# Edge network's first layer in turned form, and the codes of the slots in a PSUM bank

**Profiler page.** One profiled execution on the slowest core, in us unless ns is written; L12 is line 12 of the kernel. 1 busy time (PEld: TensorE's weight loads), 2 busy tenths in 40 slices (PEclk: granted clock), 3 DMA queues, 4 the chain that ended last, 5 costly groups with the idle time before them and its releaser, 6 DMA issues.

```text
span 1834.1 us, 28285 instructions
## 1 busy us (share of the span) xinstructions
PE 1414.2 (77%) x9006; PEld 1119.6 (61%) x9006; DVE 1241.9 (68%) x2997; ACT 838.9 (46%) x1931; POOL 1292.3 (70%) x1211
## 2 busy tenths in 40 slices
PE   3799886567666578888877777877788887779993
PEld 1466555456555456767766666756777776657772
DVE  6999872247657856666667656975676666678883
ACT  0233334456465434444433223434565556566662
POOL 6888776578878877777357777727777567777732
PEclk9899986788798789999979889988898889889997
DMA  1222234667576347787756565855355354334431
GB/s 47 56 63 63 61 70 108 190 190 233 146 211 180 99 107 169 176 184 164 173 150 186 160 172 165 236 156 151 94 146 134 93 146 110 86 96 132 133 117 47
DMA packets 446076, 247.55 MB, mean 135 GB/s; under 512 B 363261, under 2 KB 391228, under 8 KB 445780
## 3 DMA queue, kind: packets, MB, share of 16 engines
q1 hardware_dynamic: 408168, 214.47, 42.8%
q0 software_dynamic: 37760, 31.26, 7.2%
HBM read 155.46 MB, written 91.69 MB: 135 GB/s over the span
## 4 chain that ended last, share of the span: by engine, by line
PE 37%; POOL 20%; issue 10%; ACT 7%; DVE 7%; DMA 1%; POOLq 0%; ACTq 0%; DVEq 0%; SPq 0%
POOL p_cio L2402 13%; POOL p_xs L2411 6%; PE bank_e L1399 5%; PE bank_fl L1388 4%; PE bank_e L1262 4%; PE bank_e L1239 3%; PE bank_d L1262 3%; PE bank_d L1277 2%; PE bank_d L1288 2%; PE bank_e L1492 2%; PE bank_e L1536 2%; PE bank_d L1250 2%; PE bank_e L1453 1%; PE bank_e L1424 1%; PE bank_e L1437 1%
## 5 line engine op out<-in xcount | busy, mean ns | idle before, releaser
L2402 POOL DMA_INDIRECT p_cio<-table_c,row_u x196 | 235.3, 1201 | 82.0 <-issue 59.4
L2411 POOL DMA_INDIRECT p_xs<-table_x,p_code_x x196 | 205.4, 1048 | 111.1 <-issue 57.3
L2473 POOL DMA_INDIRECT out_dram<-p_res,out_u x198 | 203.7, 1029 | 110.7 <-issue 61.8
L522 POOL DMA_INDIRECT p_own<-in_x_dram,p_dst_u x198 | 234.9, 1187 | 64.4 <-issue 60.0
L2411 POOL DMA_INDIRECT p_xs<-table_h,p_code_c x196 | 204.2, 1042 | 99.0 <-issue 59.4
L2411 POOL DMA_INDIRECT p_xs<-in_x_dram,src_u x196 | 203.7, 1039 | 59.7 <-issue 59.7
L620 PE MATMUL bank<-p_hot_hi,p_hot_lo 128*128 128x392 f16 x784 | 153.4, 346 | 20.9 <-DVE p_hot_hi L965 20.4
L620 PEld LDWEIGHTS bank<-p_hot_hi,p_hot_lo 128*128 128x128 f16 x784 | 76.9, 101 | 90.0 <-DVE p_hot_hi L965 34.9
L1262 PE MATMUL bank_d<-gW,p_h1T 128*128 128x128 f32 x784 | 113.4, 292 | 2.7 <-DVE p_h L2084 2.6
L1262 PEld LDWEIGHTS bank_d<-gW,p_h1T 128*128 128x128 f32 x784 | 107.2, 208 | 4.8 <-issue 4.1
L1288 PE MATMUL bank_d<-p_hsT,gW 128*128 128x512 f32 x196 | 103.6, 610 | 4.0 <-ACT p_hsT L1616 4.0
(11 more groups left out here) (383 smaller groups left out, 3836.0 us busy)
## 6 DMA issues: line engine op xcount, KB each, us to landing
p_seg<-seg_d SPq DMA_DIRECT2D x72, 512.0 KB, 5.3
p_xin<-in_x_dram SPq DMA_DIRECT2D x97, 256.0 KB, 3.0
out_dram<-p_ot SPq DMA_DIRECT2D x97, 256.0 KB, 2.1
p_res<-in_edge_attr_dram SPq DMA_DIRECT2D x24, 512.0 KB
p_res<-dst_rows SPq DMA_DIRECT2D x24, 512.0 KB, 6.4
seg_d<-p_seg SPq DMA_DIRECT2D x24, 512.0 KB, 6.4
table_h<-p_res SPq DMA_DIRECT2D x48, 256.0 KB, 5.8
table_x<-p_res SPq DMA_DIRECT2D x48, 256.0 KB, 2.6
```

Source lines behind the costliest of these rows:

```text
L522: pool.indirect_dma_start(own[:, o % VO, t * D:(t + 1) * D], None, x, bass.IndirectOffsetOnAxis(ap=dst_u[:, n:n + 1], axis=0), bounds_chec ...
L2402: pool.indirect_dma_start(cio[:, n, :], None, table_c, bass.IndirectOffsetOnAxis(ap=row_u[:, n:n + 1], axis=0), bounds_check=last_c, oob_i ...
L2411: pool.indirect_dma_start(xs[:, g % VG, t * D:(t + 1) * D], None, table, bass.IndirectOffsetOnAxis(ap=rows[:, n:n + 1], axis=0), bounds_ch ...
L2473: pool.indirect_dma_start(out, bass.IndirectOffsetOnAxis(ap=out_u[:, n:n + 1], axis=0), res[:, n, :], None, bounds_check=last_node, oob_is ...
```

**Timings so far.**

| what | value |
|---|---|
| median of three runs | 1841.42 us (1834.07 to 1841.65) |
| profiled execution, its own time | 1835.7 us |
| its span in the profile | 1834.1 us |
| busy share of the span | PE 77%, PE weight load 61%, VectorE (DVE) 68%, ScalarE (ACT) 46%, GpSimd (POOL) 70% |
| chain that ended last, by engine | PE 37%, POOL 20%, issue 10%, ACT 7%, DVE 7% |
| same chain, its longest line | POOL p_cio L2402, 13% |
| stretch 400 to 500 us | PE 68.17 us busy, DVE 66.65, ACT 52.46, POOL 80.20, granted clock 0.82 |
| stretch 700 to 800 us | PE 88.58 us busy, DVE 65.12, ACT 48.20, POOL 76.85, granted clock 1.00 |

**Computes.**

```python
def ssp(x): return softplus(x) - log(2)
# layer 0: normalise, two graph convolutions
h = relu(layernorm(x))
for W, b in ((W1, b1), (W2, b2)):                     # degrees: histograms of src and dst
    hs = h * rsqrt(out_deg)
    agg = segment_sum(hs[src] * (src != dst), dst) + hs
    h = leaky_relu((agg * rsqrt(in_deg)) @ W + b)
x = x + h
# layer 1: edge network, weighted mean of messages
h = relu(layernorm(x))
w = ssp(edge_attr_128 @ W1 + b1)                     # 25,000 x 128 -> 25,000 x 64
w = ssp(w @ W2 + b2)
m = h[src] * (w * edge_attr_64)
s = segment_sum(m, dst) / maximum(count(dst), 1)
out = x + ssp(ssp(s @ W3 + b3) @ W4 + b4)
```

**Change tried.** The edge features of even and of odd slots are turned in two halves, both through bank e0. The first layer then has the weights as the stationary operand, 64 columns, and writes its result in turned form: even slots on partitions 0 to 63 of the bank, odd slots on 64 to 127, with the bias added the other way round. So the second layer takes that result as it is; its transposes (`step_wt`) and the copy behind them (`step_wtc`) are gone, and so are `w1T` and the use of bank fl for turning. Bank fl holds instead a copy of `dst_f` in its first 196 columns and, behind it, the low and high parts of the codes of two batches; the three comparisons that make `seg`, `hot_lo` and `hot_hi` read these from PSUM, where they read `dst_f`, `lo_c` and `hi_c` in SBUF before. Stages A, C and D are as they were.

```diff
-            w1, wst, w1T, rows = carve(W), carve(2, J, D), carve(W), carve(2, OCT)
+            w1, wst, rows = carve(W), carve(2, J, D), carve(2, OCT)
...
-            lo_c = sb("lo_c", [P, T])
-            hi_c = sb("hi_c", [P, T])
...
+            def code_at(part, first, n):
+
+                j = next(b for b in range(5) if first < BATCH_ENDS[b] * J)
+                at = T + 12 * J * (j % 2) + 6 * J * part + first - batch_start[j] * J
+                return fl[:, at:at + n]
...
-                    def step_et(o):
-                        n = nt(o)
-                        pe.wait_ge(s_er[o % 2], edge_loads(o))
-                        need(pe, S["ec0"], o)
-                        for t in range(4):
-                            last = pe.transpose(fl[:, t * P:(t + 1) * P], er[:, o % 2, t], ident[:])
-                        last.then_inc(S["et0"], 1)
+                    def step_et(o, half):
+                        if half == 0:
+                            pe.wait_ge(s_er[o % 2], edge_loads(o))
                         need(pe, S["tc"], turns[0])
                         turns[0] += 1
-                        turned[("et", o)] = turns[0]
-                        for t in range(4, n):
-                            last = pe.transpose(e0[:, (t - 4) * P:(t - 3) * P], er[:, o % 2, t], ident[:])
-                        if n == 4:
-                            last = pe.transpose(e0[:, 0:P], er[:, o % 2, 0], ident[:])
+                        turned[("et", half, o)] = turns[0]
+                        for q in range(nt(o) // 2):
+                            last = pe.transpose(e0[:, q * P:(q + 1) * P], er[:, o % 2, 2 * q + half], ident[:])
                         last.then_inc(S["t"], 1)
+                        turned[("er", o)] = turns[0]
 
                     def step_e1(o):
-                        pe.wait_ge(S["ec0"], o + 1)
-                        copied("et", o)
+                        copied("er", o)
                         need(pe, S["w1"], o)
-                        n = nt(o)
-                        for t in range(n):
-                            to = min(t + 2, n) * D
-                            pe.matmul(e2[:, t * D:to], erT[:, t // 4, (t % 4) * P:(t % 4 + 1) * P], sW1_s[:, 0:to - t * D],
-                                      start=(t == 0), stop=False, skip_group_check=True)
-                        pe.matmul(e2[:, 0:n * D], ones_3[:], bias3[:, 1, 0:n * D], start=False, stop=True,
-                                  skip_group_check=True).then_inc(S["e1"], 1)
-
-                    def step_wt(o):
+                        n = nt(o) * D
+                        for half in range(2):
+                            pe.matmul(e2[half * D:half * D + D, 0:n], sW1_s[:, 0:D], erT[:, half, 0:n], start=True, stop=False,
+                                      skip_group_check=True)
+                        pe.matmul(e2[:, 0:n], bias3[:, 1, 0:P], ones_3[:].unsqueeze(1).broadcast_to([B3, nt(o) // 2, P]),
+                                  start=False, stop=True, skip_group_check=True).then_inc(S["e1"], 1)
+
+                    def step_e2(o):
                         pe.wait_ge(S["w1"], o + 1)
-                        turn("wt", o, w1, nt(o))
-
-                    def step_e2(o):
-                        copied("wt", o)
                         need(pe, S["w2"], o)
-                        weigh(e1, w1T, sW2_2, 2, nt(o)).then_inc(S["e2"], 1)
+                        weigh(e1, w1, sW2_2, 2, nt(o)).then_inc(S["e2"], 1)
...
                     for k in range(HIST_LAST):
-                        if 0 <= k - 1 < NO:
-                            step_wt(k - 1)
                         if k < NO:
-                            step_et(k)
+                            step_et(k, 0)
                         dense(("B", k, 0))
                         if 0 <= k - 1 < NO:
                             step_e2(k - 1)
                         if k < NO:
+                            step_et(k, 1)
                             step_e1(k)
                         dense(("B", k, 1))
...
-                    def step_ec0(o):
-                        act.wait_ge(S["et0"], o + 1)
-                        need(act, S["e1"], o)
-                        act.activation(erT[:, 0], fl[:], ACT.Copy).then_inc(S["ec0"], 1)
-
-                    def step_ec1(o):
-                        copy("et", o, erT[:, 1], W if nt(o) == J else P)
-
-                    def step_wtc(o):
-                        need(act, S["e2"], o)
-                        copy("wt", o, w1T, nt(o) * D)
+                    def step_ec(o, half):
+                        if half == 0:
+                            need(act, S["e1"], o)
+                        copy(("et", half), o, erT[:, half], nt(o) * D)
...
                     for k in range(HIST_LAST):
-                        if 0 <= k - 1 < NO:
-                            step_wtc(k - 1)
                         if k < NO:
-                            step_ec0(k)
-                            step_ec1(k)
+                            step_ec(k, 0)
                         dense(("B", k, 0))
+                        if k < NO:
+                            step_ec(k, 1)
                         if 0 <= k - 1 < NO:
                             soft(k - 1, nt(k - 1) * D, e1, "e2", pq, "w2", "e2l")
...
                     dve.memset(zrow[:], 0.0).then_inc(s_init, 1)
+                    dve.tensor_copy(fl[:, 0:T], dst_f[:])
...
                         dve.tensor_tensor(seg[:, o % VS, 0:n], rows[:, o % 2, 0:n * P].rearrange("p (t i) -> p t i", i=P),
-                                          dst_f[:, cols(o)].unsqueeze(2).broadcast_to([P, n, P]),
+                                          fl[:, cols(o)].unsqueeze(2).broadcast_to([P, n, P]),
                                           ALU.is_equal).then_inc(S["seg"], 1)
...
                         dve.wait_ge(S["e1l"], o + 1)
-                        if o > 0:
-                            dve.wait_ge(S["t"], turned[("wt", o - 1)])
+                        need(dve, S["e2"], o)
                         dve.scalar_tensor_tensor(w1[:, 0:n], e2[:, 0:n], 0.0, pa[:, 0, 0:n], ALU.max,
                                                  ALU.add).then_inc(S["w1"], 1)
...
-                        dve.tensor_copy(lo_c[:, at], whole[:, 0])
-                        link(dve.tensor_copy(hi_c[:, at], whole[:, 1]))
+                        dve.tensor_copy(code_at(0, first, n), whole[:, 0])
+                        link(dve.tensor_copy(code_at(1, first, n), whole[:, 1]))
                         dve.sem_inc(S["codes"], 1)
...
                         dve.tensor_tensor(hot_lo[:, o % 2, 0:n], iota_lo[:, 0:P].unsqueeze(1).broadcast_to([P, n, P]),
-                                          lo_c[:, cols(o)].unsqueeze(2).broadcast_to([P, n, P]), ALU.is_equal)
+                                          code_at(0, o * J, n).unsqueeze(2).broadcast_to([P, n, P]), ALU.is_equal)
                         dve.tensor_tensor(hot_hi[:, o % 2, 0:n], iota_hi[:, 0:T2].unsqueeze(1).broadcast_to([P, n, T2]),
-                                          hi_c[:, cols(o)].unsqueeze(2).broadcast_to([P, n, T2]),
+                                          code_at(1, o * J, n).unsqueeze(2).broadcast_to([P, n, T2]),
                                           ALU.is_equal).then_inc(S["hot"], 1)
```

More of the change, by code:

```diff
@@ L1445, in step_agg @@
                             pe.wait_ge(S["io"], 1)
-                            pe.wait_ge(S["ec0"], NO)
                         need(pe, S["z"], o)
@@ L1613, in copy @@
                         copies[0] += 1
-                        assert turned[(what, o)] == copies[0]
+                        assert turned[what + (o,) if isinstance(what, tuple) else (what, o)] == copies[0]
                         act.wait_ge(S["t"], copies[0])
@@ L1875, in load_radial @@
                         if o >= 2:
-                            sp.wait_ge(S["t"], turned[("et", o - 2)])
+                            sp.wait_ge(S["t"], turned[("er", o - 2)])
                         edges(er, radial, s_er, o)
```

**Outcome.** The edit saved 2.4% of the run time.

The kernel with the change takes 1793.35 us, median of four runs (1791.10 to 1798.08), against 1838.80 us for the kernel before, run beside it: a ratio of 0.9762, 95% interval 0.9739 to 0.9785.

What follows compares the result with a forecast made beforehand. GpSimd's gathers were taken to bound the kernel where the change acts; 31 us on codes and 4 on x rows were summed as about 34, 1841 - 34 = 1807 us. No range; loss cases about 1840 and 1825 us.

Steps and rivals of the forecast that it cites:

- GpSimd's gathers set the pace from 337 us on, and what they lose is on the path: From about 337 us, 196 gathers of codes, then gathers of x rows, set the pace; about 34 us, all on the path.
- VectorE holds up a gather only where all its inputs lie in SBUF: Gathers beside VectorE: 2.55 us during the SBUF-only comparison at line 2176, 1.00 us during an operation with a PSUM operand.
- The gathers fall to 1.04 us, because the product of weights and the arithmetic on codes stay in SBUF: Gathers of codes fall from 1203 ns to about 1.04 us: 0.16 x 194, or 31 us.
- The two terms: 31 us on the gathers of codes and some 4 us on the first gathers of x rows, 0.15 x 27.
- The turned layer removes work off the path and is worth nothing by itself: Edge layer: four transposes and one copy a beat fewer, two wide matmuls for eight narrow; off the path, counted as nothing.
- it keeps the beats ahead of quicker gathers: The turned edge layer, though counted as nothing, keeps the beats ahead of the quicker gathers; no size given.

Runs made afterwards that it cites:

- row form: Edge layer as in the kernel before, with transposes of w1 and the copy behind them: 1824.56 us with comparisons reading PSUM, 1810.83 us with SBUF codes and comparisons cut into four.

**Why the gain was larger than forecast.**

The change took 45.5 us off, 1838.8 to 1793.35 us; the forecast was 34, from 1841 to 1807 us. **The main cause** is that gathers which GpSimd issues are no longer held up by VectorE's three long comparisons of each beat. The gathers of codes fell from 1201 to 1007 ns, 235.3 to 197.4 us over 196 of them, and the gathers of x rows behind them from 203.7 to 197.7 us: 43.9 us, and the span of the profile shrank by 44.6. With the comparisons alone put back to SBUF operands, and the edge layer left turned, the kernel took 1836.93 us against 1835.03 for the one before, and the gathers 1235 ns.

The steps of the forecast, one by one:

- *GpSimd's gathers set the pace from 337 us on, and what they lose is on the path.* Right: the sum of what the gathers lost is the change of the span, to 0.7 us.
- *VectorE holds up a gather only where all its inputs lie in SBUF.* Right for the comparisons, too wide as a rule. Of 58 gathers that started inside one of the three comparisons before, 53 were delayed, by 43.5 us in all; of 76 after, none. The Trainium skill, page "SBUF — State Buffer", section "Who interferes with whom", says that a VectorE instruction with two SBUF inputs contends with a GpSimd instruction that reads SBUF, and one with at most one SBUF input, outside certain modes, does not. By that rule this was to be expected, if a gather counts as an instruction that reads SBUF, and the trace agrees, 2.55 us against 1.00. It takes two inputs in SBUF: every delayed gather of the traces before and after started in an operation that has them, while nine (five before, four after) started in a reduction whose one input lies in SBUF, with 0.25 us or more of it still to run, and took 1.00 us.
- *The gathers fall to 1.04 us, because the product of weights and the arithmetic on codes stay in SBUF.* This is the step that failed, a term sized too small. They fell to 1.007 us: 37.9 us where 31 were put down, and 6.0 us where 4 were put down for x rows. At 1.04 us, against 0.995 undisturbed, some 9 us of delay would have been left on the gathers of codes alone; 2.5 us were left on both groups, 1.5 of them at the product. The two terms together were 8.8 us too small, of the 11.5 us by which the gain passed the forecast. Another 1.1 is a slip in the forecast's sum, as 31 and 4 make 35 and not 34; the last 1.6 is what the medians show beyond these gathers of the two profiled executions, and its cause stays open.
- *The turned layer removes work off the path and is worth nothing by itself.* Right as to the time: with all comparisons cut into short pieces, and so with equally quick gathers, the turned form took 1809.0 and the row form 1810.8 us. The forecast also said that it keeps the beats ahead of quicker gathers, and that is what it is needed for: the codes take bank fl, in which the row form turned half of its edge features. With the codes in PSUM and the row form, all turning through one bank, a beat took 13.2 us on the timeline, GpSimd waited 35.7 us for the next stage, and the kernel took 1824.6 us: 10.5 of the 45.5 us. The two parts of the change work together, though only one of them saves the time.

Why the residue is so small is in the rule for one delay. A gather that starts inside such an operation ends about 0.88 us after it (at 559.40 and 427.06 us for operations that ended at 558.52 and 426.18), where undisturbed it takes 0.995: it loses what is left of the operation, less some 0.12 us. One already under way loses nothing. So the loss of one operation grows faster than its length. One longer than the 1.30 us from one gather's start to the next cannot miss. One of 0.69 us catches, by estimate (0.69 of 1.30), only half of the time, and costs the gather 0.57 us at most (0.69 less 0.12); after the change, 8 gathers started in the 25 products. With one comparison of 1.80 us alone reading SBUF, the kernel lost some 31 us; with the same comparison in two pieces, some 14 us. The forecast gave no working for its 1.04 us, which is near the means of later stages (1029 to 1048 ns on the page of before), and did not ask how long the remaining operations of this stage are, nor how many gathers start in them.

**What to carry to other kernels.**

Where GpSimd's indirect DMAs set the pace, look at which VectorE operation each of them starts in, and put one input of the long two-input ones into PSUM, or cut them into short pieces. Sizing goes by the single operation's length and not by VectorE's busy share: here the cut alone, with no PSUM bank and no other change, gave 25.5 of the 45.5 us. And before a bank is given away, see whose turns it carried: the same PSUM codes gave 10.5 us when the turning had to share one bank, and 45.5 when the turning had been made less.

**What the runs showed of the hardware that was not expected.**

A gather that starts in an operation with two SBUF inputs waits for its end. Such an operation that starts well inside a gather is not slowed: in the kernel after, the add at 474.47 us, both inputs in SBUF, began 0.28 us into a gather of 1.00 us and took 0.68 us, and neither lost anything. But one that starts almost together with a gather can be the one that loses. Two such pairs in the kernel before:

```profile
375.17 1.29 DVE L2114 TENSOR_TENSOR p_seg<-p_res,dst_f 128x1024 f32<-128x1024 f32 x1
375.20 1.01 POOL L2402 DMA_INDIRECT p_cio<-table_c,row_u  x1 [0.30 <-issue]
...
607.32 1.85 DVE L2176 TENSOR_TENSOR p_res<-iota_hi,p_hi_c 128x1584 f16<-128x1584 f16 x1
607.33 0.99 POOL L2402 DMA_INDIRECT p_cio<-table_c,row_u  x1 [0.30 <-issue]
```

The comparisons took 0.07 and 0.05 us more than their usual 1.22 and 1.80, and the gathers lost next to nothing. In the kernel after, a comparison with an input in PSUM that began as near to a gather's start (606.67 against 606.65 us) took its usual 1.21. So the gather holds VectorE up as well, but for 0.07 us at most in these two traces. The Trainium skill, page "SBUF — State Buffer", section "Who interferes with whom", says of the modes that take the port pair for a whole instruction that whoever comes first keeps the other fully blocked; here too the first makes the other wait, but the gather does so only around its start and not for its whole 1.00 us, and the measurement decides.

The largest loss of a single gather was 1.56 us (2.55 less 0.995). That it is the reading of its row numbers from SBUF, at the start of the gather, that waits is argued from where the delay falls and was not tried.
